# Block-diagonal queries in both attentions, token-major experts, a rebuilt load order and idle products on TensorE

## The edit

- `p` of both attentions: the keys stay whole and stationary, and the queries are spread block-diagonally over four column blocks (`Z0`, `Z1`; new stage `k` on GpSimd, which in `attn0` overwrites the tile that held the block-diagonal keys). Products go from 64 of 64 columns to 16 of 256 in `attn0`, from 32 of 64 to 8 of 256 in `attn1`. The shifts are spread block-diagonally too (`MD0`, `MD1`; new stage `t` on VectorE in place of ScalarE's copy), so that 64 selector products of 64 columns become 8 of 512 (`attn0`), and 32 become 4 (`attn1`).
- `attn1`: the block-diagonal keys are written by GpSimd (`c`) from a copy by ScalarE, no longer by VectorE.
- `ffn1`: the second product of an expert has the activations stationary and the weights streaming, twice 128 columns in place of 256, so its output is token-major; VectorE multiplies by the gate as a per-partition scalar and adds in one instruction. The `selG` products and ScalarE's copies go. The zero-row terms come in by two products with K = 9 per group, and the sum is turned back by two transposes per group (`k`).
- Loads: the keys of the first two tiles come in one piece from ScalarE's queue, x in four pieces, and x's last tiles ahead of the weights.
- TensorE runs 7 products of 512 bf16 columns before the first turn of queries and 5 after it.
- The scheduler's costs, load times and urgencies are new.

```diff
+PIECES = [(0, 1), (1, 2), (2, 4), (4, 8)]
...
         SMALL = 9
+        KEYS = [(0, 2), (2, TILES)]
+
+        def keys(eng, k):
+            first, last = KEYS[k]
+            rows_of = ctxT.rearrange("(c q) n -> q c n", c=DC)
+            for r in range(4):
+                eng.dma_start(KR0[r:P:4, :, first * P:last * P], rows_of[:, :, first * P:last * P]).then_inc(ld_k[k], 16)
...
         @block.sync
         def _(sp):
-            def rows(t):
-                sp.dma_start(X[:, t, :], x[t * P:(t + 1) * P, :]).then_inc(ld_x[t], 16)
-
-            def keys(k, first, last):
-                rows_of = ctxT.rearrange("(c q) n -> q c n", c=DC)
-                for r in range(4):
-                    sp.dma_start(KR0[r:P:4, :, first * P:last * P], rows_of[:, :, first * P:last * P]).then_inc(ld_k[k], 16)
-
-            rows(0)
-            keys(0, 0, 1)
-            rows(1)
-            keys(1, 1, 2)
+            def rows(first, last):
+                sp.dma_start(X[:, first:last, :], x[first * P:last * P, :].rearrange("(t p) d -> p t d", p=P)
+                             ).then_inc(ld_x[first], 16)
+
+            rows(0, 1)
+            rows(1, 2)
             sp.dma_start(C[:, :, :], ctx_in.rearrange("(t p) d -> p t d", p=P)).then_inc(ld_c, 16)
-            rows(2)
-            rows(3)
-            keys(2, 2, TILES)
+            rows(2, 4)
+            keys(sp, 1)
+            rows(4, 8)
             sp.dma_start(CT[:, :], ctxT).then_inc(ld_kv, 16)
             sp.dma_start(WKV1[:, :], wkv1).then_inc(ld_kv, 16)
             sp.dma_start(WR0[:, :, :], wr0).then_inc(ld_f0, 16)
             for e in range(E0):
                 sp.dma_start(WF0[:, e, :, :], wf0[:, e, :, :]).then_inc(ld_f0, 16)
                 sp.dma_start(WP0[:, e, :, :], wp0[:, e, :, :]).then_inc(ld_p0, 16)
-            for t in range(4, TILES):
-                rows(t)
             sp.dma_start(WQ1[:, :, :], wq1).then_inc(ld_qo, 16)
             sp.dma_start(WO1[:, :, :], wo1).then_inc(ld_qo, 16)
...
             def keys1(t, _):
 
-                b, _ = filled(act, "attn1", t, "kv", 0)
+                b, done = filled(act, "attn1", t, "kv", 0)
                 if t >= 2:
 
                     filled(act, "attn1", t - 2, "u", 1)
-                nc.scalar.copy(V1[:, t % 2, :, 0:HD1], b[:, D:2 * D].rearrange("p (h d) -> p h d", d=HD1)
-                               ).then_inc(kh_ready, 1)
+                nc.scalar.copy(V1[:, t % 2, :, 0:HD1], b[:, D:2 * D].rearrange("p (h d) -> p h d", d=HD1)).then_inc(v1_ready, 1)
+                nc.scalar.copy(flat(KT1[:, t % 2, :, :]), b[:, 0:D]).then_inc(done, 1)
...
-            def expert(g, j):
-                b, done = filled(act, "ffn1", g, "y", j)
-                if j == 0:
-                    if g == 0:
-                        act.wait_ge(zeros_ready, 1)
-                    else:
-
-                        filled(act, "ffn1", g - 1, "o", 1)
-                    nc.scalar.activation(ACC[:, :], b[:, 0:GT], ACT.Identity, bias=Cb[:, :], scale=0.1
-                                         ).then_inc(done, 1)
+            def shared(g, j):
+                if j:
                     return
-                if j > 2:
-
-                    read_out(act, "ffn1", g, "y", j - 2)
-                e = EXPERTS[j]
-                nc.scalar.activation(YS[:, j % 2, :], b[:, 0:GT], ACT.Identity, bias=Y0n[:, e:e + 1]
-                                     ).then_inc(ys_ready, 1)
-
+                b, done = filled(act, "ffn1", g, "y", 0)
+                if g:
+
+                    filled(act, "ffn1", g - 1, "k", 0)
...
                 for c in range(DC):
-                    nc.gpsimd.tensor_tensor(KZ0[:, t % 2, c, :, :], KR0[:, c, t * P:(t + 1) * P].unsqueeze(1).to_broadcast([P, 4, P]),
+                    nc.gpsimd.tensor_tensor(Z0[:, t % 2, c, :, :], KR0[:, c, t * P:(t + 1) * P].unsqueeze(1).to_broadcast([P, 4, P]),
                                             quarter0[:, :].unsqueeze(2).to_broadcast([P, 4, P]), ALU.mult).then_inc(kz_ready, 1)
+
+            def queries0(t, _):
+
+                filled(pool, "attn0", t, "h", 3)
+                read_out(pool, "attn0", t, "q", 0)
+                for c in range(DC):
+                    nc.gpsimd.tensor_tensor(Z0[:, t % 2, c, :, :], QT0[:, t % 2, c, :].unsqueeze(1).to_broadcast([P, 4, P]),
+                                            quarter0[:, :].unsqueeze(2).to_broadcast([P, 4, P]), ALU.mult).then_inc(qz_ready, 1)
+
+            def blocks1(src, ready):
+                def f(t):
+                    for c in range(DC):
+                        nc.gpsimd.tensor_tensor(Z1[:, t % 2, :, c, :], src[:, t % 2, c, :].unsqueeze(1).to_broadcast([P, 4, P]),
+                                                quarter_[:, :].unsqueeze(2).to_broadcast([P, 4, P]), ALU.mult).then_inc(ready, 1)
+                return f
+            key_blocks1, query_blocks1 = blocks1(KT1, kz1_ready), blocks1(QT1, qz1_ready)
+
+            def keys1(t, _):
+
+                read_out(pool, "attn1", t, "kv", 0)
+                if t >= 2:
+
+                    filled(pool, "attn1", t - 2, "f", 1)
+                key_blocks1(t)
+
+            def queries1(t, _):
+
+                filled(pool, "attn1", t, "h", 1)
+                read_out(pool, "attn1", t, "w", 0)
+                query_blocks1(t)
...
+            def spread_shifts0(t, _):
+                b, done = filled(dve, "attn0", t, "t", 0)
+                nc.vector.tensor_tensor(MD0[:, t % 2, :, :], b[:, :].bitcast(bf16)[:, 0:P].unsqueeze(1).to_broadcast([P, 8, P]),
+                                        place[:, :].unsqueeze(2).to_broadcast([P, 8, P]), ALU.mult).then_inc(done, 1)
+
...
-
-            def keys1(t, _):
-                b, done = filled(dve, "attn1", t, "kv", 0)
-
-                dve.wait_ge(kh_ready, t + 1)
-                if t >= 2:
-
-                    filled(dve, "attn1", t - 2, "f", 1)
-                nc.vector.tensor_tensor(KT1[:, t % 2, :, :, :].rearrange("p b c k -> p b (c k)"),
-                                        b[:, 0:D].unsqueeze(1).to_broadcast([P, 4, D]),
-                                        quarter_[:, :].unsqueeze(2).to_broadcast([P, 4, D]), ALU.mult).then_inc(done, 1)
...
-                link(nc.vector.scalar_tensor_tensor(gate[:, :, :], rank[:, :, :], 1.0, second, ALU.is_equal, ALU.mult))
-                link(nc.vector.tensor_tensor(gate[:, :, :], gate[:, :, :], oh[:, :, :], ALU.add))
-                s = GS[:, :, 0:PARTS * E1].rearrange("p t (k e) -> p t k e", e=E1)
-                link(nc.vector.tensor_copy(s[:, :, 0, :], gate[:, :, :]))
-                link(nc.vector.tensor_tensor(GR[:, :, :], gate[:, :, :], s[:, :, 0, :], ALU.subtract))
-                link(nc.vector.tensor_copy(s[:, :, 1, :], GR[:, :, :]))
-                nc.vector.tensor_tensor(s[:, :, 2, :], GR[:, :, :], s[:, :, 1, :], ALU.subtract).then_inc(gs_ready, 1)
-
-            def zero_row(g, _):
-
-                b, done = filled(dve, "ffn1", g, "j", 0)
-                total = lsum["ffn1"][:, 0:1]
+                link(nc.vector.scalar_tensor_tensor(gate[:, :, 0:E1], rank[:, :, :], 1.0, second, ALU.is_equal, ALU.mult))
+                if g:
+
+                    filled(dve, "ffn1", g - 1, "g", 0)
+                nc.vector.tensor_tensor(gate[:, :, 0:E1], gate[:, :, 0:E1], oh[:, :, :], ALU.add).then_inc(gate_ready, 1)
+                dve.wait_ge(gate_ready, g + 1)
...
             def expert(g, j):
                 if j == 1:
                     read_out(dve, "ffn1", g, "y", 0)
-                n = g * E1 + j
-                dve.wait_ge(ys_ready, n)
-                b = at("ffn1", g, "y", j)
-                nc.vector.tensor_tensor(YG[:, j % 2, :], YS[:, j % 2, :], b[:, GT:2 * GT], ALU.mult
-                                        ).then_inc(free["Y", "dve"], 1)
+                e = EXPERTS[j]
+                b, done = filled(dve, "ffn1", g, "y", j)
+                for k in range(2):
+                    ins = nc.vector.scalar_tensor_tensor(ACC[:, k, :], b[:, k * L:(k + 1) * L], gate[:, k, e:e + 1], ACC[:, k, :],
+                                                         ALU.mult, ALU.add)
+                    if k == 0 or j == E1:
+                        link(ins)
+                if j == E1:
+                    ins = nc.vector.tensor_tensor(flat(ACC[:, :, :]), b[:, GT:2 * GT], flat(ACC[:, :, :]), ALU.add)
+                ins.then_inc(done, 1)
                 read_out(dve, "ffn1", g, "y", j)
-                add = nc.vector.tensor_tensor(ACC[:, :], ACC[:, :], YG[:, j % 2, :], ALU.add)
-                if j < E1:
-                    link(add)
-                else:
-                    add.then_inc(acc_ready, 1)
...
+            def warm(n):
+                for _ in range(n):
+                    mm(bank["S"][3][:, :], identb[:, :], identb[:, :].unsqueeze(1).to_broadcast([P, 4, P]))
...
             def turn_queries0(t, _):
                 b, done = claim(pe, "attn0", t, "q", 0)
@@ -1248,6 +1279,8 @@
```

(159 more changed lines are left out.)

169 lines of the change are left out of this document (90 added, 79 removed), and 45 rows, old and new, of the table URGENCY.

## What the kernel has to compute

```python
x = x + _L0_xattn_ref(_layernorm(x), ctx_512, ctx_512)   # 32 query heads of 8 features over 8 key/value heads, softmax
x = x + _L0_ffn_ref(_layernorm(x), ...)                  # 2 experts, hidden 1024, squared leaky relu; the top one, times its probability
x = x + _L1_xattn_ref(_layernorm(x), ctx_512, Wq, Wkv_expand, Wout)  # 16 heads of 16 features, causal softmax
x = x + _L1_ffn_ref(_layernorm(x), ...)                  # as follows

h = x @ down_w + down_b
probs = jax.nn.softmax(x @ router_w + router_b - COST_LAMBDA * cost)
topv, topi = jax.lax.top_k(probs, 2)
gate = jax.nn.softmax(topv)
for k in range(2):
    mask = jax.nn.one_hot(topi[..., k], 8)
    acc = 0
    for e, (w1, b1, w2, b2) in enumerate(expert_params):  # hidden 128, 256, 384, 512, twice over
        hm = h * mask[..., e:e + 1]                       # zero where e was not picked
        acc = acc + (_gelu(_gelu(hm) @ w1 + b1) @ w2 + b2)
    out = out + acc * gate[..., k:k + 1]
out = out + 0.1 * (_gelu(_gelu(h) @ shared_w1 + shared_b1) @ shared_w2 + shared_b2)
out = out @ up_w + up_b + (_gelu(x) @ core_w + core_b)
```

## Baseline

| what | value |
|---|---|
| time, median of 3 runs | 390.66 us |
| the profiled execution: its own time, its span | 389.83 us, 387.8 us |
| PE busy (matmul), instructions | 345.8 us (89%), 5105 |
| PEld busy (weight load) | 282.2 us (73%) |
| DVE busy | 163.6 us (42%), 481 |
| ACT busy | 150.4 us (39%), 349 |
| POOL busy | 90.8 us (23%), 134 |
| mean granted TensorE clock | 0.977 |
| chain that ended last | PE 82%, issue 6%, DVE 4%, the DMA queue's own 3%, ACT 3% |
| DMA | 12.84 MB, queues busy 90% and more until about 38 us |

### Profiler output for the unedited kernel

One profiled execution on the slowest core, in us unless ns is written; L12 is line 12 of the kernel. 1 busy time (PEld: TensorE's weight loads), 2 busy tenths in 40 slices (PEclk: granted clock), 3 DMA queues, 4 the chain that ended last, 5 costly groups with the idle time before them and its releaser, 6 DMA issues.

```text
span 387.8 us, 11733 instructions
## 1 busy us (share of the span) xinstructions
PE 345.8 (89%) x5105; PEld 282.2 (73%) x5105; DVE 163.6 (42%) x481; ACT 150.4 (39%) x349; POOL 90.8 (23%) x134
## 2 busy tenths in 40 slices
PE   2365679899998999899999999899999999996996
PEld 1234568777785887788788896788877888885784
DVE  4360473007730346088502684016364156327034
ACT  3012424332153332347142140433553666666452
POOL 6832423422342113142122430042100000200000
PEclk9999969989999999899999999999999999999899
DMA  3999000000000000000000000000000001000000
GB/s 87 288 401 365 8 1 3 3 3 2 0 3 3 3 3 2 3 3 3 0 5 3 0 1 2 5 0 2 0 2 27 3 1 32 0 0 15 14 1 29
DMA packets 7106, 12.84 MB, mean 33 GB/s; under 512 B 2576, under 2 KB 5392, under 8 KB 6288
## 3 DMA queue, kind: packets, MB, share of 16 engines
q1 hardware_dynamic: 7056, 12.10, 9.0%
HBM read 11.04 MB, written 1.05 MB: 31 GB/s over the span
## 4 chain that ended last, share of the span: by engine, by line
PE 82%; issue 6%; DVE 4%; SPq 3%; ACT 3%; POOL 1%; DMA 1%; DVEq 0%; POOLq 0%
PE Y L1243 27%; PE S L1243 27%; PE H L1243 24%; SPq L679 2%; PE S L1321 2%; DMA WKV<-in_wkv 1%; ACT PT L766 1%; PE S L1429 1%; PE S L1330 1%; POOL X L891 1%; SPq L674 1%; DVE XN L1002 0%; DVE MN L1030 0%; ACT YS L842 0%; PE S L1249 0%
## 5 line engine op out<-in xcount | busy, mean ns | idle before, releaser
L1243 PE MATMUL Y<-WP,A 128*128 128x256 f32 x256 | 64.0, 399 | 0.0
L1243 PE MATMUL H<-XT,WF 128*128 128x256 f32 x256 | 62.1, 391 | 0.0
L1243 PEld LDWEIGHTS Y<-WP,A 128*128 128x128 f32 x256 | 48.9, 199 | 8.1 <-issue 1.5
L1243 PEld LDWEIGHTS H<-XT,WF 128*128 128x128 f32 x256 | 47.9, 194 | 7.9 <-issue 1.5
L907 POOL TENSOR_TENSOR A<-R 128x512 f32<-128x512 f32 x32 | 33.2, 1040 | 61.9 <-PE Y L1243 57.5
L824 ACT ACTIVATE A<-H,B 128x256 f32<-128x256 f32 x84 | 35.6, 471 | 30.8 <-PE H L1243 30.7
L1243 PE MATMUL Y<-A,W 128*128 128x256 f32 x168 | 45.9, 383 | 0.4 <-DVE YG L1206 0.4
L1243 PE MATMUL H<-GH,W 128*128 128x256 f32 x168 | 44.6, 392 | 0.3 <-ACT GH L813 0.3
L796 ACT ACTIVATE R<-H 128x512 f32<-128x512 f32 x32 | 19.1, 598 | 47.4 <-POOL A L907 24.0
L1243 PEld LDWEIGHTS H<-GH,W 128*128 128x128 f32 x168 | 31.9, 195 | 5.7 <-issue 0.6
L1243 PEld LDWEIGHTS Y<-A,W 128*128 128x128 f32 x168 | 30.6, 192 | 6.3 <-issue 1.1
(11 more groups left out here) (171 smaller groups left out, 492.4 us busy)
## 6 DMA issues: line engine op xcount, KB each, us to landing
W<-in_w SPq DMA_DIRECT2D x2, 1344.0 KB, 9.2
WF<-in_wf SPq DMA_DIRECT2D x2, 1024.0 KB, 9.0
WP<-in_wp SPq DMA_DIRECT2D x2, 1024.0 KB, 11.1
X<-in_x SPq DMA_DIRECT2D x8, 128.0 KB, 7.5
out_dram<-X SPq DMA_DIRECT2D x8, 128.0 KB, 1.7
KR<-in_ctxT SPq DMA_DIRECT2D x4, 192.0 KB, 3.2
KR<-in_ctxT SPq DMA_DIRECT2D x8, 32.0 KB, 2.1
C<-in_ctx_in SPq DMA_DIRECT2D x1, 256.0 KB, 3.2
```

What stands on the lines that cost most here:

```text
L1243: return nc.tensor.matmul(o, a, b, start=start, stop=stop, skip_group_check=shared)
```

## Expected

TensorE was taken as the bound, busy 345.8 of 387.8 us. Savings of 5 + 1.5 + 8 + 5 - 5 + 5 = 19.5 us gave 371 us, 8 times in 10 between 361 and 383 us.

## Timing with the edit

The edit saved 5.6% of the run time.

The kernel takes 370.4 us (median of 4 runs, 367.7 to 373.4) against 390.9 us; the ratio is 0.944, 95% interval 0.937 to 0.951. The profiled execution took 373.4 us with a span of 371.4 us, the longest of the four. The ratio is over the fast runs alone and leaves this one out, as a slow one, 1.6% above the fastest. The kernel before, profiled, had 389.8 and 387.8 us.

The account below looks back on a forecast made before the run.

Parts of the forecast that it names:

- The probabilities: Wider products in both attentions save 5 us in `attn0`, 1.5 us in `attn1`, and 8 us of idle time called issue.
- the gaps called issue: 64-column products stand behind 10.2 us of TensorE idle time; with 24 products for 128, 8 us of it goes.
- The products that spread the gates: In the experts, 32 gate products of 256 columns go, saving up to 5 us, below their overlapping 8.7 us.
- 128-column pieces cost the experts nothing: Splitting the experts' second product into pieces of 128 columns costs nothing.
- The start: About 5 us saved: the 6.6 us wait for attention weights partly scheduled around, x and keys earlier, perhaps less slow clock.
- The idle products: At the start, TensorE's idle products may spare some slow clock; part of the start's 5 us, with no separate size.
- turned sums, gates and zero rows: In the experts, turned sums, fp32 gate turns and zero rows add 40 records at about 0.12 us: 5 us back.
- way to a slower kernel: Longer chains make TensorE wait 1.5 us in each of 16 attention tiles, issue gaps stay: about 396 us; slower 0.05.

## Afterwards

### Why the prediction was right, and which terms were off

The main cause of the gain is the one the prediction put first: the probabilities' products in pieces of 256 and 512 columns in place of 64. With these products alone cut back to 64 columns, and new tiles, stages, orders and loads kept, the kernel took 391.0 us, against 370.4 us with them whole and 390.9 us before the change.

- The prediction's sum was 19.5 us and 371 us; 20.5 us and 370.4 us were measured. Two terms were off in opposite directions: the probabilities gave 6 us more than the sum had, and all the other terms together nothing where it had 5 us. That the sum came within 1 us is luck.
- The probabilities were priced at 14.5 us: 5 and 1.5 us for the shorter time of the products, 8 of the 10.2 us of idle time called issue. That term is mis-sized: they measured 20.6 us. All of the idle time in front of the first attention's score products went (10.2 to 0.0 us), and some gaps had a second price that the sum left out: with the products cut, the granted clock fell after two of the four gaps of the middle part (0.83 over the 10 us windows around them) and eight expert matmuls took 3.1 and 3.5 us in place of 1.9 us. From the first expert product to the last group (the middle part), cutting the products cost 15.6 us: 5.7 us of gaps, 2.9 us of expert products at the slow clock after two of them, 2.9 us for the first attention's scores (0.48 us in each of six tiles), about 1.6 us for the other three groups by their busy times, 1.4 us more for the score products around the four gaps; some 1 us is not assigned. The start took 4.7 us more, of which 4.4 us are gaps; it varies by 2 us between executions.
- The step that the gaps called issue belong to the 64-column products held in the main. With only the first attention's score products cut, the time rose by 12.4 us and 6.6 us of issue came back; with the shift products and the second attention cut instead, which adds more matmuls, it rose by 4.6 us with 1.7 us of issue, of which 0.7 us stand in the value products, of 128 columns. The two add up to 17.0 us and all of them cut cost 20.6 us, so the price of a group depends on what else is short. What makes TensorE stop stays open: in the five gaps looked at in the middle part a 16 KB block of instructions began to come in 2.4 to 2.7 us before TensorE went on, and no run changed that.
- The products that spread the gates were priced at up to 5 us, from column counts, and not at their busy time of 8.7 us. The row behind this has 64 products of 64 columns, 4,096 in all; the prediction counts them as 1,024, as if four always ran side by side. Thirty-two products of the gates' size put back cost 3.1 us by the medians, with intervals that overlap, and 3.5 us by the trace from the first expert product to the end, 0.11 us each.
- That 128-column pieces cost the experts nothing held nearly: 45.1 us busy in 336 matmuls after, 45.9 us in 168 before. By the distance between starts, eight of 128 columns take 0.89 us where four of 256 took 0.86 us, about 1.3 us over all of them.
- The start was priced at 5 us in all. The loads alone are worth more than that: with the old loads back, and an order of stages made for the new ones, the kernel took 375.9 us, 5.5 us more, as VectorE waited 2.9 us for a later tile of x ahead of the second tile's shifts. The wait of 6.6 us for the attention weights is gone. Against this the new order puts the zero-row products (6.6 us, mostly at the slow clock; 4.5 us before, in the steady part) ahead of the first expert product, so that this one starts only 1.8 us earlier (51.4 against 53.2 us).
- The idle products were given a little credit for the clock. Without them the kernel took 372.2 us, with an interval that overlaps. With them the first tile's score products ran fast for half a microsecond or, in other executions, throughout, and TensorE then waited 3.6 to 3.9 us for VectorE, so no gain is shown.
- What is left is a cost that the prediction named too small. If everything but the probabilities' products is kept the time is that of before (391.0 us), though loads and gate products give 5.5 and 3 us; so, if these add up, the rest of the change costs some 8 us, where the prediction charged 5 us for turned sums, gates and zero rows. The traces show of it the wait of the turned sum for VectorE, 2.8 us in two places, its products, 1.9 us busy, the zero-row products, 2.8 us busy, and 2.1 us more for the terms moved into the slow start. These busy times overlap with others, and no run took the parts out one by one.
- The prediction's way to a slower kernel was that longer chains over VectorE and GpSimd make TensorE wait 1.5 us in each of 16 attention tiles and that the gaps stay. Its price of 396 us doesn't come out of its own terms: 371, 24 for the waits and 8 for the gaps make 403 us. It did not come true in the steady part: after the first 51 us PE waited in all about 8 us in the kernel after, 4.4 of them for the gates and turned sums of the experts and 1.3 us for an attention's shifts.

### What to carry to other kernels

Where a stage is a long run of short matmuls, look for idle time called issue inside the run. Count it with the slow clock that can follow it, and price a wider form of the same columns (here operands spread block-diagonally by an engine that has time) by both, beside its own shorter time. A group's busy time is no price where matmuls overlap: take the distance between starts in the timeline.

### What the runs showed of the hardware

- PE stopped for 0.7 to 3.9 us in the middle of runs of 64-column matmuls, with no wait that the profile shows. In each of the five gaps looked at in the steady part the transfer of one 16 KB block of instructions had begun 0.8 to 1.8 us earlier; that it is the cause is not shown. With the same columns in products of 256 and 512 no idle time called issue stands in the waits of the kernel after.
- The granted clock of the records did not tell the pace in the first 40 us of the kernel before. Its slices there say 0.9 or more, but 64 selector products took 1.07 us at 23.5 us, against 0.71 us at 108.8 us.
- GpSimd wrote each block-diagonal tile of 128x512 in 1.04 to 1.05 us, and its busy time rose from 90.8 to 134.3 us, with hardly a longer mean for its other work of that size (1,051 ns after, 1,040 ns before, for the squares).
